# Gate by channel, centred output weights, and convolutions over tap-shifted input, in a bidirectional scan layer

## The diff under test

The gate moves behind the transposition: `z` is computed with channels on partitions, TensorE transposes the plain `acc`, and VectorE multiplies the PSUM bank by `z` into `gated_t`, in place of ScalarE's copy. The output weights (`w_out`, `w_down`) are centred once at the start, so that the projected rows have a mean of zero; the two scalings, the semaphore between and the addition become two fused operations, each on 256 columns. The mean and variance are still measured. A convolution becomes four products, each with 128 contracted rows (4 taps x 32 channels) and 32 output columns, that write four partition groups of the bank. Their input `x_taps` holds four shifted copies of the projected input: a block is stored to DRAM, and loaded by four DMAs into one of two buffers. Forward and backward share it. The order of the pieces changes with that, and the first row's backward convolutions move ahead of its scan.

```diff
+CONV_GAP = 9
+LOAD_GAP = 4
-        "conv_fwd": (4, 4), "conv_bwd": (4, 4), "x_proj": (4, 4), "c_t": (.5, 1), "d_term": (2, 2)}
+        "conv_fwd": (1, 1), "conv_bwd": (1, 1), "x_proj": (4, 4), "c_t": (.5, 1), "d_term": (2, 2)}
...
+CONVS = [(j, name) for j in range(J) for name in ("conv_fwd", "conv_bwd")]
...
+    + several("in_proj", NEXT, [0, 1, 2, 3]) + [(name, j, NEXT, 0) for j, name in CONVS] + several("x_proj", NEXT, [0])
...
+        if name == "conv_fwd":
+            first = max(first, last["in_proj", arg, whose] + CONV_GAP)
+            if arg >= 2:
+                first = max(first, last["conv_bwd", arg - 2, whose] + LOAD_GAP)
...
+            def load_taps(row, j):
+                sp.wait_ge(x_rows_stored[j], row.count(16, 16))
+                for k in range(D_CONV):
+                    sp.dma_start(x_taps[k * CH:(k + 1) * CH, j % 2, :, :],
+                                 x_rows[row.parity, j, :, k:k + L + PAD].rearrange("(g c) t -> c g t", c=CH)).then_inc(x_taps_loaded[j % 2], 16)
...
+                if name == "in_proj":
+                    emptied(sp, row, ("in_proj", arg))
+                    sp.dma_start(x_rows[row.parity, arg], wide[:, arg * (L + PAD):(arg + 1) * (L + PAD) + PAD]).then_inc(x_rows_stored[arg], 16)
+                    if arg < 2:
+                        load_taps(row, arg)
+                if name == "conv_bwd" and arg + 2 < J:
+                    sp.wait_ge(bank_filled, Fill(row, name, arg).filled())
+                    load_taps(row, arg + 2)
...
-                    taps = wide[:, arg * (L + PAD):(arg + 1) * (L + PAD) + PAD]
-                    last = products([(conv_diag[:, 0, arg, tap, :], taps[:, tap:tap + L]) if name == "conv_fwd" else
-                                     (conv_diag[:, 1, arg, tap, :], taps[:, 2 * PAD - tap:2 * PAD - tap + L])
-                                     for tap in range(D_CONV)], span=share(D_CONV))
+                    r = int(name == "conv_bwd")
+                    pe.wait_ge(x_taps_loaded[arg % 2], row.count(16 * D_CONV * J // 2, 16 * D_CONV * (arg // 2 + 1)))
+                    for g in range(GROUPS):
+                        last = pe.matmul(banks[g * CH:(g + 1) * CH, f.bank, :], conv_taps[:, r, arg, g, :], x_taps[:, arg % 2, g, r * PAD:r * PAD + L],
+                                         start=True, stop=True)
...
-                    last = products([(normed_t[:, k, arg * P:(arg + 1) * P], w_in[:, k, D_INNER:2 * D_INNER]) for k in range(K_MODEL)], span=share(K_MODEL))
+                    last = products([(w_in[:, k, D_INNER + arg * P:D_INNER + (arg + 1) * P], normed_t[:, k, :]) for k in range(K_MODEL)], span=share(K_MODEL))
...
+                for w, n, made in ((w_out, J, w_out_summed), (w_down, H, w_down_summed)):
+                    dve.tensor_reduce(w_sums[:, 0:n], w[:, :, :], mybir.AxisListType.X, ALU.add).then_inc(made, 1)
+                    dve.wait_ge(made, 1)
+                    last = dve.scalar_tensor_tensor(out=w[:, :, :], in0=w_sums[:, 0:n].unsqueeze(2).broadcast_to([P, n, D_MODEL]), scalar=-1.0 / D_MODEL,
+                                                    in1=w[:, :, :], op0=ALU.mult, op1=ALU.add)
...
-                    for t in (*ON_DVE, ON_POOL):
-                        if t == ON_POOL:
-                            dve.wait_ge(pool_acc_made, row.count(STEPS, STEPS))
-                        dve.tensor_tensor(acc[:, row.parity, t, :], acc[:, row.parity, t, :], z[:, t, :], ALU.mult).then_inc(gated, 1)
+                elif name == "gated_t":
+                    f = Fill(row, name, arg)
+                    emptied(dve, row, ("z", arg))
+                    dve.wait_ge(bank_filled, f.filled())
+                    dve.tensor_tensor(gated_t[:, arg, :], BANK(f), z[:, arg, :], ALU.mult).then_inc(bank_emptied[f.bank], 1)
...
-                    for k, t in enumerate(tiles):
-                        last = dve.tensor_scalar(rows(k), rows(k), mean_vars[kind][:, t, 0:1], rstds[kind][:, t:t + 1], ALU.subtract, ALU.mult)
-                    last.then_inc(ln[kind]["scaled"], 1)
...
-                    dve.wait_ge(ln[kind]["scaled"], count)
-                    two = x1[:, 2 * arg:2 * arg + 2, :].rearrange("p t d -> p (t d)")
-                    dve.tensor_tensor(two, BANK(f), two, ALU.add).then_inc(bank_emptied[f.bank], 1)
+                    for k, t in enumerate(tiles):
+                        last = dve.scalar_tensor_tensor(out=x1[:, t, :], in0=rows(k), scalar=rstds[kind][:, t:t + 1], in1=x1[:, t, :],
+                                                        op0=ALU.mult, op1=ALU.add)
+                    last.then_inc(bank_emptied[f.bank], 1)
```

More of the change, by code:

```diff
@@ L21 @@
 PAD = D_CONV - 1
+CH = P // D_CONV
+GROUPS = P // CH
+CONV_GAP = 9
+LOAD_GAP = 4
 STEPS = 2 * N_STATE
@@ L45 @@
         "gate_proj": (2, 2), "up_proj": (2, 2), "down_proj": (6, 6), "x_t": (.5, 1), "in_proj": (2, 2),
-        "conv_fwd": (4, 4), "conv_bwd": (4, 4), "x_proj": (4, 4), "c_t": (.5, 1), "d_term": (2, 2)}
+        "conv_fwd": (1, 1), "conv_bwd": (1, 1), "x_proj": (4, 4), "c_t": (.5, 1), "d_term": (2, 2)}
 def several(name, whose, args, first=0):
     return [(name, k, whose, first) for k in args]
+CONVS = [(j, name) for j in range(J) for name in ("conv_fwd", "conv_bwd")]
 START = (
[L55 to L58, removed]
+    [("norm_in", 0, HERE, 0)] + several("x_t", HERE, range(K_MODEL)) + several("in_proj", HERE, range(J))
+    + [(name, j, HERE, 0) for j, name in CONVS[:-1]] + [("x_proj", 0, HERE, 0), ("conv_bwd", J - 1, HERE, 0)]
+    + [("dt_fwd", 0, HERE, 0), ("c_t", 0, HERE, 0)] + several("dt_fwd", HERE, range(1, J)))
 FIRST_ONLY = (
-    several("conv_bwd", HERE, range(J), 2) + [("x_proj", 1, HERE, 0), ("c_t", 1, HERE, 0)]
+    [("x_proj", 1, HERE, 2), ("c_t", 1, HERE, 0)]
     + [x for k in (0, 2) for x in several("dt_bwd", HERE, [k]) + several("d_term", HERE, [k]) + several("z", HERE, [k, k + 1])
@@ L74 @@
     + several("down_proj", TAIL, [0]) + several("x_t", NEXT, [1]) + several("down_proj", TAIL, [1])
[L75 to L78, removed]
+    + several("in_proj", NEXT, [0, 1, 2, 3]) + [(name, j, NEXT, 0) for j, name in CONVS] + several("x_proj", NEXT, [0])
+    + several("dt_fwd", NEXT, [0]) + several("d_term", NEXT, [0]) + several("dt_fwd", NEXT, [1])
+    + several("d_term", NEXT, [1]) + several("dt_fwd", NEXT, [2]) + several("c_t", NEXT, [0]) + several("dt_fwd", NEXT, [3]))
 LAGS = {
-    "sp": {"": (4, {"gate": 0, "z": 0, "down_proj": 6})},
+    "sp": {"": (4, {"gate": 0, "z": 0, "down_proj": 6, "conv_bwd": 0})},
     "act": {"": (4, {"conv_bwd": 2, "norm_x1": 2, "x_t": 2, "conv_fwd": 2, "z": 2})},
-    "dve": {"stats": (0, {}), "": (2, {"gate": 0, "up_proj": 0})},
+    "dve": {"stats": (0, {}), "": (2, {"gate": 0, "up_proj": 0, "gated_t": 0})},
     "pool": {"": (8, {})},
@@ L89 @@
 PAIRED = {("z", k, HERE): ("z", k + 1, HERE) for k in range(0, T, 2)}
-PAIRED |= {("conv_fwd", j, NEXT): ("conv_fwd", j + 1, NEXT) for j in range(0, J, 2)}
-PAIRED |= {("conv_bwd", j, HERE): ("conv_bwd", j + 1, HERE) for j in range(0, J, 2)}
+PAIRED |= {("conv_fwd", j, NEXT): ("conv_bwd", j, NEXT) for j in range(J)}
 PAIRED |= {("gate_proj", i, TAIL): ("gate_proj", i + 1, TAIL) for i in range(0, H, 2)}
-ON_VECTOR = ("out_proj", "down_proj", "up_proj")
+ON_VECTOR = ("gated_t", "out_proj", "down_proj", "up_proj")
 TABLES = {"exp": "natural_log_exp_and_others", "softplus": "softplus"}
@@ L102, in needs @@
         "in_proj": [("x_t", k) for k in range(K_MODEL)],
-        "conv_fwd": [("in_proj", arg)], "conv_bwd": [("in_proj", arg)],
         "x_proj": [("conv_bwd" if arg else "conv_fwd", j) for j in range(J)],
@@ L284, in build @@
         w_in = sb("w_in", [P, K_MODEL, 2 * D_INNER])
-        w_conv = sb("w_conv", [P, 2, J, D_CONV])
         b_conv = sb("b_conv", [P, 2, J])
-        conv_diag = sb("conv_diag", [P, 2, J, D_CONV, P])
+        conv_taps = sb("conv_taps", [P, 2, J, GROUPS, CH])
+        x_taps = sb("x_taps", [P, 2, GROUPS, L + PAD])
         w_skip = sb("w_skip", [P, 2, J])
@@ L299, in build @@
         marker = sb("marker", [P, 1])
+        w_sums = sb("w_sums", [P, H])
         x = sb("x", [P, T, D_MODEL])
@@ L316, in build @@
         drive = sb("drive", [P, DRIVES, L])
+        w_conv = drive[:, 0, 0:2 * GROUPS * J * D_CONV].rearrange("p (r g j k) -> p r g j k", r=2, g=GROUPS, j=J)
+        ident_taps = drive[:, 1, 0:CH]
         h = sb("h", [P, 2, J, L])
         acc = sb("acc", [P, 2, T, D_INNER])
-        z = sb("z", [P, T, D_INNER])
+        z = sb("z", [P, J, L])
         wide = sb("wide", [P, PAD + H * (L + PAD)])
@@ L331, in build @@
         down_i32 = h[:, :, :, :].rearrange("p a j t -> p (a j t)")[:, 0:H * D_MODEL].bitcast(I32)
+        x_rows = nc.dram_tensor("x_rows", (2, J, P, L + 2 * PAD), F32, kind="Internal").ap()
         b_rows = nc.dram_tensor("b_rows", (2, 2, N_STATE, L), F32, kind="Internal").ap()
@@ L341, in build @@
         reset_made = sem("reset_made")
```

(51 more changed lines are left out.)

## The computation

```python
# per direction; the backward one runs on the reversed sequence
xc = silu(conv(x_in, conv_w) + conv_b)
dt, B, C = split(xc @ xp_w.T, [64, 80])
dt = softplus(dt @ dt_w.T + dt_b)
h = exp(dt * A) * h + dt * x * B          # 16 states, 512 steps
y = (h . C + D * xc) * silu(z)
# layer
x_in, z = split(layernorm(x) @ in_proj_w.T)
x = x + layernorm((y_fwd + y_bwd) @ out_proj_w.T)
g = layernorm(x)
x = x + layernorm((silu(g @ wg.T) * (g @ wu.T)) @ wd.T)
```

## The kernel as it stood

| | |
|---|---|
| time, median of 3 | 2104.6 us (2103.54 to 2105.23) |
| time of the profiled execution | 2106.03 us |
| its span | 2104.2 us |
| mean granted TensorE clock | 0.881 |
| VectorE (DVE) busy | 1867.8 us (89%) |
| GpSimd (POOL) busy | 1591.1 us (76%) |
| TensorE (PE) matmuls busy | 1584.2 us (75%) |
| ScalarE (ACT) busy | 1388.8 us (66%) |
| DMA | 86.42 MB |

### Profiler output for the unedited kernel

How to read it: one execution, slowest core, us unless ns; L and a number is a source line. 1 busy time by engine, 2 the same in 40 slices (tenths; PEclk the granted TensorE clock), 3 DMA queues, 4 the chain that set the end, 5 groups by cost and what they waited for, 6 DMA issues and landing times. The chain is left out here.

```text
span 2104.2 us, 23553 instructions
## 1 busy us (share of the span) xinstructions
PE 1584.2 (75%) x6976; PEld 1006.6 (48%) x6976; DVE 1867.8 (89%) x1907; ACT 1388.8 (66%) x2008; POOL 1591.1 (76%) x844
## 2 busy tenths in 40 slices
PE   6777677787768877778677877778777787767567
PEld 2454454444535444454443545445454454545454
DVE  3999898997999989899899988999899997989973
ACT  3778756768576685767767586675767768576531
POOL 2988977788777886688777887778877888777840
PEclk9989778899988998899889998899998899889558
DMA  3111011011111111011111112111111011111100
GB/s 115 56 35 41 31 61 31 27 54 41 46 31 36 46 46 44 28 46 40 42 41 30 49 33 56 36 30 47 31 50 42 25 56 41 36 30 36 50 15 10
DMA packets 55568, 86.42 MB, mean 41 GB/s; under 512 B 7954, under 2 KB 21522, under 8 KB 55444
## 3 DMA queue, kind: packets, MB, share of 16 engines
q1 hardware_dynamic: 55444, 84.92, 13.5%
HBM read 80.18 MB, written 4.72 MB: 40 GB/s over the span
## 5 line engine op out<-in xcount | busy, mean ns | idle before, releaser
L486 POOL TENSOR_TENSOR drive<-dtx,b_wide 128x1024 f32<-128x1024 f32 x512 | 1206.2, 2360 | 280.7 <-DVE h L791 280.2
L791 DVE TENSOR_TENSOR_SCAN h<-decay,drive 128x1024 f32<-128x1024 f32 x512 | 1166.6, 2279 | 60.2 <-issue 55.4
L655 PE MATMUL h_t<-ident,h 128*128 128x128 f32 x4096 | 641.2, 302 | 321.3 <-DVE acc L815 295.2
L546 ACT ACTIVATE decay<-dt,a_neg 128x511 f32<-128x511 f32 x1024 | 661.4, 681 | 311.3 <-DVE h L791 308.2
L655 PEld LDWEIGHTS h_t<-ident,h 128*128 128x128 f32 x4096 | 518.1, 156 | 630.4 <-DVE h L791 478.9
L815 DVE SCALAR_TENSOR_TENSOR acc<-h_t,c_nat,acc 128x512 f32<-128x512 f32 x765 | 538.4, 730 | 55.4 <-PE h_t L655 53.4
L505 POOL TENSOR_TENSOR acc<-acc,h_scaled 128x512 f32<-128x512 f32 x255 | 324.5, 1272 | 16.5 <-ACT h_scaled L560 16.5
L560 ACT ACTIVATE h_scaled<-h_t,c_nat 128x512 f32<-128x512 f32 x256 | 174.6, 682 | 220.2 <-PE h_t L655 202.3
L693 PE MATMUL banks<-wide,conv_diag 128*128 128x512 f32 x512 | 255.0, 618 | 26.0 <-ACT dt L623 19.6
L532 ACT ACT_TABLE_LOAD x183 | 234.8, 1283 | 3.2
L517 POOL TENSOR_TENSOR dtx<-dt,xc 128x512 f32<-128x512 f32 x64 | 80.8, 1269 | 146.2 <-ACT dt L623 146.2
(11 more groups left out here) (75 smaller groups left out, 1034.9 us busy)
## 6 DMA issues: line engine op xcount, KB each, us to landing
b_wide<-b_rows SPq DMA_DIRECT2D x256, 256.0 KB, 3.2
x<-in_u SPq DMA_DIRECT2D x16, 512.0 KB, 5.1
out<-x SPq DMA_DIRECT2D x16, 256.0 KB, 2.2
w_in<-in_in_proj_w SPq DMA_DIRECT2D x1, 1024.0 KB, 6.0
acc<-in_w_gate SPq DMA_DIRECT2D x1, 768.0 KB, 6.8
acc<-in_w_up SPq DMA_DIRECT2D x1, 768.0 KB, 8.4
h<-in_w_down SPq DMA_DIRECT2D x1, 768.0 KB, 9.8
w_out<-in_out_proj_w SPq DMA_DIRECT2D x1, 512.0 KB
```

Of the source, the lines that this page charges most:

```text
L486: pool.tensor_tensor(drive[:, at:at + 2, :], dtx[:, r, j:j + 2, :], b_wide[:, step % B_RING, :].unsqueeze(1).broadcast_to([P, 2, L]), ALU. ...
L546: act.activation(decay[:, slot % RING, lo:lo + L - 1], dt[:, r, j, lo:lo + L - 1], ACT.Exp, scale=a_neg[:, r, j, n:n + 1]).then_inc(decay_ ...
L655: last = pe.transpose(h_t[:, number % 2, j * P:(j + 1) * P], h[:, step % 2, j, t * P:(t + 1) * P], ident[:, :])
L791: dve.tensor_tensor_scan(pair(h[:, step % 2], j), pair(decay, bank), pair(drive, slot % DRIVES), 0.0, ALU.mult, ALU.add).then_inc(scan_mad ...
```

## Measured

Change in run time: +0.5%.

The changed kernel took 2114.8 us, the median of 12 runs, against 2105.0 us for the kernel before: a ratio of 1.005, with a 95% interval of 1.0035 to 1.0065. It is slower by half a per cent, where faster by 1.3% was forecast. The profiled execution has a span of 2113.1 us at a mean granted TensorE clock of 0.813 (0.881 before).

The account below looks back on a forecast made before the run. The prediction took VectorE to set the pace: 2104.6 us, less 7.7 for the gate and 26 for the residual, plus 6 in the first row, gives 2077 us, range 2060 to 2096.

Parts of the forecast that it names:

- VectorE's savings: On VectorE, the gate's products read from PSUM save 7.7 us and the residual's fused operations 26 us.
- Centring the weights: At the start, this work should fit into the 25.0 us for which VectorE waits ahead of the first scan.
- TensorE has slack: The old convolutions cost TensorE 255.0 us; whatever the new ones cost in column groups, TensorE has room for it.
- strongest way to slower: TensorE stalls on late shifted input, starving the scan's transposes: 48 us over eight rows, end at 2125 us; slower 0.10.
- Mostly hidden: In later rows, nine slots, some 15 us, mostly cover the convolutions' load through DRAM; about 1 MB landed in 6.0 us.
- 6 us more: In the first row, a store, two rounds of loads and the channel-buffer wait add 6 us ahead of the first scan.

## Afterwards

### Why the prediction was wrong

The forecast was 2077 us, faster by 1.3%, and the kernel took 2114.8 us, slower by 0.5%. **The main cause is the new convolutions, which cost about 63 us: with the gate and the centred weights alone, and the old convolutions, the kernel took 2051.5 us.** By the starts of the scans, 19 us of that lie ahead of the first scan, 5 us in the first row and 43 us in the six later ones (252.6 us a row for 245.5); the end is 2.5 us shorter. In the start there is no scan yet beside which the trip through DRAM could run. In the later rows TensorE and ScalarE, which each work in order, stand waiting at the convolutions, and with them the transposes and decays that VectorE needs next. The forecast gave the convolutions 6 us in all. Its error there was larger than the final miss of 38 us, because it also gave the two other parts 20 us too little.

- *VectorE's savings.* The forecast took 7.7 us from the gate and 26 us from the residual, 33.7 us. The sizes were right: the groups fell by 9.1 and 26.1 us, 35.2 us. For the gate that was luck. It was priced at 692 ns for a product read from PSUM against a mean of 989 ns from SBUF, but in the trace before 25 of the 32 old products took 0.68 us too, as the new ones do; seven, the first product in each of seven rows, took 2.05 to 2.12 us and are the whole saving. Why they were long stays open. As to time the step was cautious: with these two parts alone the kernel became 53.6 us faster, since VectorE's idle time fell as well, from 236.4 to 212.9 us. One such wait is plain in the trace before: TensorE waited 26.6 us for the gated tiles before it could transpose them, and VectorE then about 2 us in each later row for transposes queued behind. Centring the weights fitted into the start, as forecast: with it and the old convolutions the first scan came at 50.1 us for 50.2.

- *"TensorE has slack".* By busy time it had, and the convolutions' matmuls fell from 255.0 to 94.3 us. But TensorE works in order, and while it waits for late input the transposes behind wait with it: where the new convolutions stand, VectorE's sums wait 8.9 us a row for transposes. The forecast had this as its strongest way to slower, and left it out of the sum.

- *"Mostly hidden" in nine slots.* This step failed. Nine slots of 245 us for 128 are 17.2 us (the forecast has some 15), and they are counted from the input projection on TensorE; the store stands 4 slots behind it and the loads wait for the store; the third and fourth block have only 4 slots after the convolution that frees their buffer. One block's four loads were issued from 977.35 to 978.67 us, landed until 984.85, and the convolution started at 984.99 after 3.89 us of idle TensorE. Over later rows TensorE waited 47 us. Without the trip from the second row on, the kernel took 2089.6 us, 25 us less; that is half of the 48 us at which the forecast priced its strongest way to slower. With the transfers going on but unread it took 2085.9 us, so the wait is the cost and not the traffic.

- *What the forecast left out: ScalarE's place in the order.* It took ScalarE's 168.27 us of 245 for room enough. But ScalarE makes the decays that the next scans need, into four buffers, so its lead over the scan is two scans. For each block of the new convolutions it loads the silu table (1.28 us), converts two banks (1.3 us) and loads the other table back (1.28 us), 3.9 us without a decay; four times within eight slots. Without the trip this is what bounds the stretch: the scans still waited 8.2 us a row there, and with exp in the place of silu, so that no table changes, the wait was gone, a row took 9.0 us less and the kernel 2025.9 us. This is more than the convolutions had lost, since the old ones change the table too: with them scans wait 7.6 us a row for decays, and 8.9 us in the changed kernel. What is new in the changed kernel's later rows, as far as VectorE's waits show it, is thus mostly the sums' wait for transposes (10.5 us a row for 5.5); the table loads are what holds the time up once that is gone. The Trainium skill says under "What ACT_TABLE_LOAD costs" in "ScalarE: Activation LUTs" that a load takes about 1283 ns, and with a drain some 2.66 us for each switch; the trace agrees with the load, 1283 ns on average, and shows a switch at 1.28 us without the drain. The rule of the Trainium skill on the same page, under "Table sets: the hidden batching unit", is to batch calls by table set. The trace bears it out only in part, as the changed kernel has fewer table loads (256 for 267) and its scans wait no less for decays.

- *Why fewer table loads did not help.* The place in the order decides. The change puts both products of a block into one slot and has ScalarE convert them 2 slots later, so it first waits for TensorE, 35.8 us in all. Blocks set 6 slots apart still took 250.3 us a row, with 61.5 us of waiting before the table loads; with the conversion 4 slots behind the products as well, the wait was 0.5 us, a row 244.6 us and the kernel 2059.5 us, with the same work, loads and transfers. Later placement alone, with TensorE's waits in later rows gone, had gained nothing (2115.7 us), and ScalarE waited 47.1 us.

- *The start.* The forecast had 6 us more; the first scan came 19.0 us later (69.2 us for 50.2), and 12.3 us of that is added to VectorE's wait for the first decays. Here there is no scan yet that runs beside the trip. The first block's store was issued behind the loads of the feed-forward weights and took until 23.6 us, its loads until 30.8 us, and the old convolutions had begun at 17.7 us. Issuing all stores ahead of the loads brought the last convolutions 4 us forward but the first scan only 1 us: the projection that follows then ran its eight matmuls in 5.99 us, at a granted clock of 0.61, instead of 3.67 us at 1.00. Four other runs with the start of the changed kernel had their first scan between 69.6 and 73.6 us, so a difference of 1 us says little.

- *The granted clock* fell from 0.881 to 0.813, and is not the main cause: the fastest of the kernels had 0.808. In the start it can cost some, as that projection shows.

What stays open is the start: a start without the trip was not tried, and the first row's backward convolutions were moved ahead of the first scan too, so that the trip costs all of the 19 us is read from the timeline alone. Nor was it followed up why the late conversions still left a row at 244.6 us, where no table changes and no trip gave 240.2; nor was the late conversion tried without setting the blocks apart.

### What to carry to other kernels

An engine with idle time on average can still be the one that the pacing engine waits for next: ask how far ahead of it the engine runs, in buffers, and compare that lead with the longest block of other work put in one place, table loads included. Put a piece that drains a bank far enough behind the products that its engine never waits for them; here, with the blocks set apart, 2 slots more were worth 35 us. A wait that is taken away may only uncover the next: without the trip the sums waited 4.9 us a row less where the convolutions stand, and the row became 3.4 us shorter. For a trip through DRAM count the slots from the issue of the store to the first use, for each buffer that has to be freed first, and expect the start to pay most of it.

### What the runs showed of the hardware

Four products with 128 rows and 32 output columns each, on four column groups, ran side by side: 512 matmuls took 94.3 us busy where as many of 128x128 took 255.0. The Trainium skill ("TensorEngine Tiling (Array Packing)", "Theoretical Speedup") gives up to 4 times for 32 columns; the busy time here shows 2.7 times. The granted clock is the reason that it is not more: 16 of the new matmuls took 1.92 us at a granted clock of 1.00 (2.4 GHz), in a stretch in which TensorE had worked without a gap, and 3.64 us at 0.50 (1.2 GHz), after 3.89 us of waiting for the tiles; 16 of the old ones took 7.03 us at 1.00. At the same clock that is 3.7 times. Over all of them the granted clock was 0.70 for the new matmuls and 0.98 for the old. The 32 stores of 259 KB for the trip landed in 6.1 us (median), while the 16 stores of 256 KB of the output landed in 2.2 us on the same queue; the former stand between loads of the same trip, but what makes the difference was not isolated. And a change of table costs ScalarE its 1.28 us and next to nothing beside it: without the trip in later rows, two conversions ran from 960.49 us for 1.27 us, the load from 961.77 for 1.28 us, and the decays from 963.07 us.
